# Second-pass product first in each attention step of a two-layer vision block

## What was changed

In each attention step the call of `p2` moves up, ahead of `p1` of the next tile and of the side item. `pvs` stays last. No instruction is added or taken away, and no other engine's order changes.

```diff
                         if s == 0:
                             p1(g)
+                        if r >= LAG:
+                            p2(r - LAG, k)
                         if g + 1 < end1:
                             p1(g + 1)
                         if b + 1 < B and s in SIDE_PE:
                             side_item(b + 1, *SIDE_PE[s])
-                        if r >= LAG:
-                            p2(r - LAG, k)
                         if k == 7 and r >= LAG:
                             pvs(r - LAG, 0)
```

## The program it belongs to

```python
attn = softmax(einsum('bhnd,bhmd->bhnm', q, k) * scale, axis=-1)
oh = one_hot(argmax(q_all @ W_gp.T, axis=-1), 20)
G = einsum('bng,bmg->bnm', oh, oh)          # heads 0-5 use G, heads 6-11 use 1 - G
attn = attn * Gh
attn = attn / (attn.sum(axis=2, keepdims=True) + 1e-08)
out = einsum('bhnm,bhmd->bhnd', attn, v)
```

## Where the time went without the edit

| quantity | value |
|---|---|
| median of three runs | 2490.46 us |
| the profiled execution, its own time | 2493.38 us |
| span of its profile | 2491.6 us |
| TensorE busy | 2006.5 us (81%) |
| VectorE busy | 1360.5 us (55%) |
| ScalarE busy | 1209.5 us (49%) |
| GpSimd busy | 626.3 us (25%) |
| ScalarE busy from 249 to 311 us | 55.84 of 62 us, TensorE clock 1.00 |
| ScalarE busy from 1370 to 1433 us | 54.84 of 63 us, TensorE clock 0.84 |

### Profiler output for the unedited kernel

How to read it: one execution, slowest core, us unless ns; L and a number is a source line. 1 busy time by engine, 2 the same in 40 slices (tenths; PEclk the granted TensorE clock), 3 DMA queues, 4 the chain that set the end, 5 groups by cost and what they waited for, 6 DMA issues and landing times.

```text
span 2491.6 us, 38152 instructions
## 1 busy us (share of the span) xinstructions
PE 2006.5 (81%) x14474; PEld 1137.2 (46%) x14474; DVE 1360.5 (55%) x2652; ACT 1209.5 (49%) x2329; POOL 626.3 (25%) x667
## 2 busy tenths in 40 slices
PE   5478886678886678886768776629999999999998
PEld 3123322623332623332622112617777777777775
DVE  4287763887763887764777734823333334333332
ACT  2189993279984279883368873202212222122121
POOL 5330001355301355301345401431111111111101
PEclk8779997869997869997868888859999999999999
DMA  4522210043420053420033200062224223221221
GB/s 162 167 70 70 70 50 11 6 164 129 128 66 13 1 171 121 129 72 13 1 133 114 94 28 11 26 220 60 32 36 108 32 34 104 37 33 28 35 35 21
DMA packets 150563, 176.65 MB, mean 71 GB/s; under 512 B 85206, under 2 KB 114458, under 8 KB 150442
## 3 DMA queue, kind: packets, MB, share of 16 engines
q1 hardware_dynamic: 124330, 92.31, 13.1%
q0 software_dynamic: 24512, 78.04, 11.8%
q10 hardware_dynamic: 1600, 4.72, 0.6%
HBM read 83.51 MB, written 78.93 MB: 65 GB/s over the span
## 4 chain that ended last, share of the span: by engine, by line
PE 57%; DVE 16%; ACT 13%; issue 7%; DMA 4%; SPq 1%; POOL 1%; POOLq 0%; DVEq 0%
PE ps L1182 16%; PE ps L1197 15%; ACT ps L777 7%; PE ps L1004 6%; PE ps L1028 5%; ACT E L785 4%; PE ps L1015 4%; PE ps L953 3%; PE ps L946 3%; DVE E L1465 3%; DVE st L1241 2%; DVE mn L1334 2%; DMA tT<-xg_d 2%; PE ps L1101 1%; PE ps L1125 1%
## 5 line engine op out<-in xcount | busy, mean ns | idle before, releaser
L1334 DVE TENSOR_REDUCE mn<-ps 128x1 f32<-128x1024 f32 x384 | 467.2, 1220 | 197.2 <-PE ps L1015 194.2
L892 ACT ACTIVATE h<-ps,b1T 128x256 f32<-128x256 f32 x408 | 171.4, 471 | 662.2 <-PE ps L1182 662.2
L777 ACT ACTIVATE ps<-ps,mn 128x1024 f32<-128x1024 f32 x384 | 423.4, 1103 | 91.4 <-DVE mn L1334 91.4
L1182 PE MATMUL ps<-tT,w1s 128*128 128x256 f16 x3672 | 410.9, 274 | 46.4 <-DMA tT<-xg_d 46.4
L785 ACT ACTIVATE E<-ps 128x1024 f32<-128x1024 f32 x384 | 397.9, 1036 | 76.7 <-PE ps L1028 72.5
L1182 PEld LDWEIGHTS ps<-tT,w1s 128*128 128x128 f16 x3672 | 361.2, 98 | 94.3 <-DMA tT<-xg_d 47.3
L1197 PE MATMUL ps<-w2s,h 128*128 128x384 f16 x2448 | 403.4, 326 | 0.0
L1015 PE MATMUL ps<-ks,qs 96*128 96x512 f16 x768 | 263.9, 431 | 132.4 <-ACT ps L777 98.9
L1028 PE MATMUL ps<-qs,ks 119*128 119x512 f16 x768 | 260.1, 424 | 70.0 <-ACT E L785 62.3
L1197 PEld LDWEIGHTS ps<-w2s,h 128*128 128x128 f16 x2448 | 239.5, 98 | 154.6
L728 POOL DMA_INDIRECT out_dram<-yo,meta x68 | 106.1, 1560 | 687.2 <-DVE yo L1595 639.1
(11 more groups left out here) (222 smaller groups left out, 2137.0 us busy)
## 6 DMA issues: line engine op xcount, KB each, us to landing
at<-in_L_ffn_w_dram POOLq DMA_DIRECT2D x24, 768.0 KB, 5.1
w_d<-at POOLq DMA_DIRECT2D x48, 384.0 KB, 3.3
qk_d<-stg SPq DMA_DIRECT2D x72, 256.0 KB
qs<-qk_d SPq DMA_DIRECT2D x48, 192.0 KB, 2.7
ks<-qk_d SPq DMA_DIRECT2D x48, 192.0 KB, 3.1
w1s<-w_d POOLq DMA_DIRECT2D x6, 1152.0 KB, 7.0
w2s<-w_d POOLq DMA_DIRECT2D x6, 1152.0 KB, 12.2
xn<-in_x_dram SPq DMA_DIRECT2D x4, 1536.0 KB, 9.0
```

The lines of the kernel that those rows point to most:

```text
L777: nc.scalar.activation(scratch, scratch, ACT.Exp, bias=mn[r % 2][:, k:k + 1], scale=-1.0, accum_out=rsum[r % 2][:, k:k + 1]).then_inc(exps ...
L892: last = nc.scalar.activation(h32[:, o, :], bank(q % 3)[:, (o % 2) * TT:(o % 2 + 1) * TT], ACT.Gelu, bias=b1T[:, e * FO + o:e * FO + o + 1 ...
L1182: last = nc.tensor.matmul(bank(q % 3)[:, (o % 2) * TT:(o % 2 + 1) * TT], w1s[par][a][:, c, o * P:(o + 1) * P], tT[:, x_ * CC + c, :], star ...
L1334: nc.vector.tensor_reduce(mn[r % 2][:, k:k + 1], p1_slots[g % 2].rearrange("p a n -> p (a n)"), axis=AX.X, op=ALU.min).then_inc(maxima, 1)
```

## Timing with the edit

Run time went up by 1.8%.

The kernel takes 2534.06 us (median of 4 runs, 2533.24 to 2542.9) against 2489.64 us for the kernel before on the same chip: ratio 1.0182, 95% interval 1.015 to 1.0214. It is slower by 44 us; the forecast was 2525 us in a range of 2482 to 2575. The profiled execution took 2533.24 us by its own time, its span 2531.5 us.

What follows compares the result with a forecast made beforehand. ScalarE was taken to set attention's pace, at 2.08 us a step without side items. About 50 us lost there less 15 us won beside side items gave +35 us, 2525 us, range 2482 to 2575 us.

Steps and rivals of the forecast that it cites:

- e1: ScalarE's first-pass exponential in attention, not a run: 1.10 us, a term of the new two-step loop; comes later beside side items.
- e2: ScalarE's second-pass exponential in attention, not a run: 1.04 us; its 0.63 us wait beside a side product was to go.
- The loop away from side items: Attention steps without side items: a new loop through ScalarE, TensorE and VectorE, about 4.6 us per two steps, costing about 50 us.
- the forecast's sum for the loop: Two attention steps: 1.16, 0.5, 0.6, 1.22 and 1.10 us make about 4.6 us; 5.5 us at halved clock.
- The gain beside side items: Attention steps beside side items: the second exponential's 0.63 us wait goes, first-pass work comes later; 15 us won.
- the netting of the two waits: Beside side items: the second exponential's shorter waits set against later first-pass product, reduction and exponential; 15 us won.

## Review

### Why the prediction came out right, and where it missed

In this section p1 and p2 are TensorE's score products of the first and the second pass, mx is VectorE's row reduction of a first-pass tile (it reads p1's output), e1 and e2 are ScalarE's exponentials of the two passes, and side items are the next image's products that TensorE takes in between. A step is one tile of each pass, k its number within eight. The forecast was 2525 us, 35 over before: 50 us lost in steps away from side items, 15 us won beside them.

**The main cause** of the 44 us is that p1 of the next tile now stands behind p2 on TensorE. p1 used to start when the e1 of the step before had ended; now it also waits for that step's e2, because p2 waits for it. This closes a loop over two steps, e2, p2, p1, mx, e1, e2. In the trace it takes 4.60 us, 2.30 us a step, against 2.08 us where ScalarE's two exponentials follow each other without a wait. With p1 put back ahead of p2, and p2 still ahead of the side item, the kernel took 2475.74 us. With 0.42 us of work added in front of mx, the changed order lost 70 us and the old order 25, so mx lies in what paces the changed order.

TensorE took its matmuls in order, and the trace shows it: p2 started at 1377.21, p1 at 1377.65, although the e1 that frees p1's buffer had ended at about 1376.1 and TensorE stood idle for 0.47 us ahead of p2. The Trainium skill, page "TensorE: Matmul & The Clock Gate", section "The mechanism", says that matmuls start and end strictly in program order; this trace agrees, with those two starts.

**The loop away from side items: its length right, its cost too high.** The forecast had 4.6 us for the loop, and the trace has 4.60. The cost was charged on 176 steps at 0.3 us on average. The last image's attention grew by 15.1 us, but only 80 of its 96 steps have both passes: 0.19 us a step. In its last 16 steps there is no p1, mx or e1, so no loop can close, and they took 32.7 us before and 32.6 after. The steps of the other three images that have both passes and lie outside the stretch of the side items, 81 of them, grew by 23 us, 0.28 a step. Together that is 38 us, where the sum had about 50.

In the last image the cost does not lie where 2.30 against 2.08 would put it. The five steps k = 2 to 6 of each eight took 11.43 us before and 11.65 after, as the old order had waits of its own there (e1 waited 7 us in sum for mx, 8 after). The three steps k = 7, 0 and 1 took 7.42 and 8.72 us. There TensorE also takes a part of the product with the values at the end of step 7 and of step 0 (the one between p1 at 1364.36 and p2 at 1367.22 took 1.93 us), whose time the forecast's sum for the loop left out, and the granted clock is low: 0.52 from 1362.5 to 1369.0 us, 0.99 from there to 1382.7. With p1 put back ahead of p2 they took 7.45 us, so the order costs this too; how much of it is the loop through mx, and how much TensorE's own work at the low clock, stays open.

**The gain beside side items: wrong, in sign.** The forecast had 15 us won there, because e2 had waited for a p2 that stood behind a side product. The waits of e2 did shrink in the middle stretches of the first three images, by about 35 us in sum (46 to 11). But e1 waited about 40 us more for mx (2 to 43; 85 of the 207 steps had such a wait over 0.1 us, 5 before), and these stretches took about 13 us longer. The two waits give 5 of the 13 us; the rest was not traced. With p2 first in the steps with a side item alone, the kernel took 2506.56 us, 16.5 us more than before. The failed step is the netting of the two waits: the same loop closes beside side items, so what e2 gained, e1 lost. (That run mixes both orders, so its 16.5 us is no exact price of the 13.) The 72.5 us of e2's waits were also not mainly the side items' doing: with p2 ahead of the side item and p1 still first, 62.2 us of them remained.

**The size.** Some 38 us from steps away from side items, 13 us beside them and 1 us in the first 16 steps of image 1 make 52 us, and about 12 us came back in the stages between and behind the attention (not traced further): 40 us by the two spans, 44 us by the medians. That the forecast of +35 us came near was luck in good part, because errors cancelled: 12 us too much on the loop, 28 us too little beside side items, and the 12 us given back, which it did not have.

**The clock.** The granted clock in the last image's attention went from 0.85 to 0.83 and in the third's it stayed at 0.95, while that one lost 10 us all the same. What the small drop cost in the last image was not separated from the order.

The page "Perfetto Trace Analysis" of the Trainium skill, section "Optimization Strategy", advises to find the gaps on the engine in question and the instruction that releases each. The page of the profile agrees that this is the place to look: the gaps ahead of e1 went from 91.4 to 176.1 us, and mx released 174.3 of them.

### What to carry to other kernels

On an engine that works in order, moving an instruction up also makes everything that it overtakes wait for its releaser. Before such a move, list for both instructions what they wait for, follow the loop through all engines, and divide its length by the steps it spans; if that exceeds the pace of the busiest engine, expect the new loop to take back what the move wins, and perhaps more (here 46 us of waits won, 85 lost). Price it against the mean step and not the best one (here 2.36 and 2.08 us in the last image), and only in steps that have every part of the loop. Of two instructions of one engine that feed the same consumer, try the one with the longer way back to the consumer (here p1, through mx) first: p1, p2, side item took 2475.74 us, p2, p1, side item 2534.06.

### What was not expected

An extra reduction of 0.42 us put ahead of each mx in the old order cost 25 us, although VectorE was idle for about a quarter of the attention (160 of 220 us busy in the third image). It landed on the path in some steps: e1 waited for mx 55 times instead of 33, and 112.8 us instead of 91.4. Idle time of an engine over a stretch is not slack in each of its steps.
